# Quantised attention, self part: which engine divides the softmax rows and which one rounds the output

### What is the reference?

```python
def _div_clamp_fp8(x, scale):
    y = jnp.clip(x.astype(jnp.float32) / scale, -FP8_MAX, FP8_MAX)
    y = y.astype(jnp.bfloat16).astype(jnp.float32)
    return _fp8_roundtrip(y)

def _gqa(q, k, v):
    scale = 1.0 / np.sqrt(q.shape[-1])
    scores = jnp.einsum('bsghd,btgd->bghst', q, k) * scale
    p = jax.nn.softmax(scores, axis=-1)
    return jnp.einsum('bghst,btgd->bsghd', p, v)
...
core = _gqa(q, k, v).reshape(b, s, nh * d)
...
catq = _div_clamp_fp8(cat, proj_smooth)
return jnp.einsum('bsi,oi->bso', catq, wproj) * (proj_in_scale * proj_w_scale)
```

### Which lines change?

`divide_beside=True` is passed for the self part alone. GpSimd then multiplies the rows by the inverted sums, and VectorE runs the two instructions of `finish` right after `prepare` of the same pair. The cross part keeps the old assignment.

```diff
+    def divide(engine, t):
+        for s in range(segments):
+            part = probs[:, t % 3, s * W:(s + 1) * W]
+            engine.tensor_scalar(part, part, sums[:, t % 4, s:s + 1], None, ALU.mult).then_inc(divided, 1)
...
                     nc.vector.reciprocal(sums[:, t % 4, :], sums[:, t % 4, :]).then_inc(inverted, 1)
-                    dve.wait_ge(inverted, t + 1)
-                    for s in range(segments):
-                        part = probs[:, t % 3, s * W:(s + 1) * W]
-                        nc.vector.tensor_scalar(part, part, sums[:, t % 4, s:s + 1], None, ALU.mult).then_inc(divided, 1)
+                    if not divide_beside:
+                        dve.wait_ge(inverted, t + 1)
+                        divide(nc.vector, t)
                 if i >= 5 and (i - 4) % tiles_per_out == 0:
                     j = (i - 4) // tiles_per_out - 1
                     dve.wait_ge(out_read, j + 1)
                     if j >= 2:
                         dve.wait_ge(finished, j - 1)
                     prepare(dve, j)
+                    if divide_beside:
+                        if j >= 1:
+                            dve.wait_ge(finished, j)
+                        finish(dve, nc.vector, j).then_inc(finished, 1)
...
         def _(pool):
+            if divide_beside:
+                for t in range(tiles):
+                    pool.wait_ge(inverted, t + 1)
+                    divide(nc.gpsimd, t)
+                return
...
-                def finish(pool, j):
+                def finish(engine, issue, j):
...
-                    pool.wait_ge(grid_ready, j + 1)
-                    nc.gpsimd.tensor_tensor(shifted[:], low, grid, ALU.add).then_inc(rounding, 1)
-                    pool.wait_ge(rounding, j + 1)
+                    engine.wait_ge(grid_ready, j + 1)
+                    issue.tensor_tensor(shifted[:], low, grid, ALU.add).then_inc(rounding, 1)
+                    engine.wait_ge(rounding, j + 1)
...
-                    return nc.gpsimd.tensor_tensor(dst, shifted[:].rearrange("p (h t) -> p h t", h=2),
-                                                   grid.rearrange("p (h t) -> p h t", h=2), ALU.subtract)
+                    return issue.tensor_tensor(dst, shifted[:].rearrange("p (h t) -> p h t", h=2),
+                                               grid.rearrange("p (h t) -> p h t", h=2), ALU.subtract)
...
-                                   load_more=load_cross if n == NH - 1 else None)
+                                   load_more=load_cross if n == NH - 1 else None, divide_beside=True)
```

More of the change, by code:

```diff
@@ L2393, in attention_rows @@
 def attention_rows(nc, g, mem, name, tiles, segments, score, product, evacuate, prepare, finish, tiles_per_out,
-                   project_out, add_out, load_more=None):
+                   project_out, add_out, load_more=None, divide_beside=False):
     W = SK // segments
@@ L2508, in _ @@
                         pool.wait_ge(finished, j)
-                    finish(pool, j).then_inc(finished, 1)
+                    finish(pool, nc.gpsimd, j).then_inc(finished, 1)
 def quantized_attention(nc, g, quant):
```

### What did one profiled run look like?

How to read it: one execution, slowest core, us unless ns; L and a number is a source line. 1 busy time by engine, 2 the same in 40 slices (tenths; PEclk the granted TensorE clock), 3 DMA queues, 4 the chain that set the end, 5 groups by cost and what they waited for, 6 DMA issues and landing times. The chain is left out here.

```text
span 2143.7 us, 28141 instructions
## 1 busy us (share of the span) xinstructions
PE 1883.4 (88%) x9865; PEld 1081.0 (50%) x9892; DVE 1174.4 (55%) x2307; ACT 968.7 (45%) x2071; POOL 630.9 (29%) x685
## 2 busy tenths in 40 slices
PE   4996578988978999898999999999989999968976
PEld 1432336745423573585347753377643666533443
DVE  6748235935436793792666635666420132357847
ACT  3665124623328673572626635266421122234766
POOL 6314127502517341241512221222213034114101
PEclk9999888998999999999999999999988999988998
DMA  8820331002010000101000000000021433153200
GB/s 152 141 89 1 84 116 34 13 32 122 0 39 0 1 1 1 60 1 59 1 1 1 1 1 1 0 1 1 1 101 70 179 121 145 65 172 111 68 2 20
DMA packets 46294, 107.77 MB, mean 50 GB/s; under 512 B 9628, under 2 KB 28841, under 8 KB 40998
## 3 DMA queue, kind: packets, MB, share of 16 engines
q1 hardware_dynamic: 43084, 97.11, 15.2%
q0 software_dynamic: 3072, 8.87, 1.3%
HBM read 75.30 MB, written 21.07 MB: 45 GB/s over the span
## 5 line engine op out<-in xcount | busy, mean ns | idle before, releaser
L2758 PEld LDWEIGHTS bank<-qa_cross_probs_t,qa_vx 128*128 128x128 f32 x1024 | 123.9, 191 | 84.9 <-ACT qa_cross_probs_t L2494 84.9
L2486 ACT ACTIVATE qa_cross_probs<-bank,qa_cross_neg_max 128x512 f32<-128x512 f32 x128 | 88.2, 689 | 155.6 <-DVE qa_cross_neg_max L2455 155.4
L2758 PE MATMUL bank<-qa_cross_probs_t,qa_vx 128*128 128x128 f32 x1024 | 145.6, 285 | 4.8 <-ACT qa_cross_probs_t L2494 4.8
L2455 DVE TENSOR_REDUCE qa_cross_neg_max<-bank 128x1 f32<-128x512 f32 x128 | 88.5, 691 | 96.3 <-PE bank L2752 92.7
L2752 PE MATMUL bank<-qa_kx,qa_qx 128*128 128x512 f32 x256 | 130.6, 594 | 3.5 <-PEq L49 3.5
L2572 POOL TENSOR_TENSOR qa_cross_shifted<-qa_cross_low,qa_cross_grid 128x512 f32<-128x512 bf16 x32 | 36.9, 1154 | 256.6 <-DVE qa_cross_grid L2565 256.6
L406 DVE TENSOR_REDUCE ca_neg_max<-bank 128x2 f32<-128x1024 f32 x64 | 77.6, 1222 | 30.9 <-PE bank L330 30.8
L2065 ACT ACTIVATE f_hid<-bank,f_b 128x320 f32<-128x320 f32 x64 | 33.8, 528 | 131.7 <-PE bank L1994 131.7
L406 DVE TENSOR_REDUCE ia_neg_max<-bank 128x2 f32<-128x1024 f32 x64 | 77.5, 1221 | 21.7 <-PE bank L330 21.7
L2005 PE MATMUL bank<-f_w,f_hid 128*128 128x256 f32 (+1 forms) x384 | 88.9, 384 | 0.5 <-ACT f_hid L2065 0.5
L2486 ACT ACTIVATE qa_self_probs<-bank,qa_self_neg_max 128x256 f32<-128x256 f32 x128 | 59.5, 470 | 56.3 <-DVE qa_self_neg_max L2455 56.3
(11 more groups left out here) (556 smaller groups left out, 4430.8 us busy)
## 6 DMA issues: line engine op xcount, KB each, us to landing
f_w<-in_f_w SPq DMA_DIRECT2D x21, 1024.0 KB, 7.5
ca_k<-ca_k_parts SPq DMA_DIRECT2D x48, 128.0 KB, 5.0
ia_k<-k_scratch SPq DMA_DIRECT2D x8, 768.0 KB, 7.1
f_w<-in_f_w SPq DMA_DIRECT2D x1, 3840.0 KB, 18.7
ca_q<-ca_q_parts SPq DMA_DIRECT2D x48, 64.0 KB, 4.8
key_windows<-la_rows SPq DMA_DIRECT2D x12, 256.0 KB, 3.7
k_scratch<-f_w SPq DMA_DIRECT2D x4, 768.0 KB, 4.2
ia_q<-q_scratch SPq DMA_DIRECT2D x8, 384.0 KB, 5.7
```

The costliest lines, as they stand in the source:

```text
L2455: nc.vector.tensor_reduce(neg_max[:, i % 4, :], score_bank(i)[:].rearrange("p (s w) -> p s w", w=W), AX.X, ALU.max, negate=True).then_inc( ...
L2486: nc.scalar.activation(probs[:, i % 3, cols], score_bank(i)[:, cols], ACT.Exp, bias=neg_max[:, i % 4, s:s + 1], accum_out=sums[:, i % 4, s ...
L2758: last = nc.tensor.matmul(bank[:, kk * P:(kk + 1) * P], vx[:, b * KC + c, h // 2 * HD:(h // 2 + 1) * HD], probs_t[:, c, :], start=(c == 0) ...
```

### What were the times without the change?

| | before |
|---|---|
| median of 3 runs | 2149.98 us |
| the profiled execution: its own time / span in the trace | 2145.52 us / 2143.7 us |
| TensorE busy over the span | 1883.4 us (88%) |
| VectorE busy | 1174.4 us (55%) |
| ScalarE busy | 968.7 us (45%) |
| GpSimd busy | 630.9 us (29%) |
| first half's tiles, window 726 to 838 us: TensorE / VectorE / ScalarE / GpSimd busy | 105.41 / 76.28 / 66.83 / 36.97 us of 112 |

### What did the forecast say?

VectorE's loop over the odd maximum, 5.4 us, was to become the bound, the pair taking about 5.5 us. Some 27 pairs gave +17.5 us, the halves' ends -2 us: sum +15 us, 2165 us, range 2153 to 2175 us.

### Faster or slower?

Run time went up by 1.1%.

The kernel became slower. It took 2173.14 us (median of four runs, 2168.42 to 2176.75) where the kernel before took 2149.7 us (four runs): a ratio of 1.0111, 95% interval 1.009 to 1.0132. The ratios in this document are worked out over the single runs and can differ a little from the quotient of the medians.

A forecast was written before the change was run, and what follows sets the result against it.

The forecast's parts named there:

- VectorE's order, not its load: Self attention: VectorE hardly idles, but add and subtract, 0.69 us each, come before the next odd maximum and lengthen its loop.
- The loop's size: VectorE's loop from odd maximum to odd maximum: 3.05 + 0.05 + 0.94 + 1.38 = 5.4 us, against 3.9 us in the old loop.
- The interference: Self attention: a divide on GpSimd may hold up VectorE's clamp, adding 0.1 us to the pair.
- the cost of a divide on GpSimd: Self attention: some 0.4 us each, taken as half of a 694 ns shape.
- the transposes have slack: Self attention: the transposes that wait for GpSimd's divides can wait, since these are short, some 0.4 us each.
- The count of pairs: Self attention: some 27 of 32 pairs in both halves feel the longer pair, +17.5 us.
- The 2 us that a shorter last rounding was to give back: End of each half: the last rounding is about 1 us shorter on VectorE, -2 us in all.
- The three misjudged terms: Self attention: 0.1 us for the held-up clamp, 27 of 32 pairs affected, and -2 us from the last roundings.
- The way to the other side: Self attention: pair drops 0.3 us to TensorE's need, -10 us over 32 pairs, 2140 us; faster by over 0.2%: 0.13.

### Why was the prediction right?

The main cause is VectorE's order. Moving the rounding's add and subtract to VectorE put 1.34 us in front of the maximum of every second tile, inside a loop that had 0.96 us of slack. The loop runs from that maximum over exponentials, copy and evacuation on ScalarE to clamp and grid, and back to the maximum; it became the bound, and a pair of tiles went from 4.87 to 5.64 us. The loop grew by 1.73 us: 1.34 for the two instructions and 0.45 because the stretch from the clamp to what follows it went from 0.86 to 1.31 us, less 0.06 elsewhere; the slack took 0.96 of it, and 0.77 us a pair were left. With the same instructions one place later in VectorE's order, behind the next maximum, the pair took 4.77 us and the self attention 162.1 us, against 185.7 us after the change and 161.5 us before. With the rounding on VectorE and the divides left there too, the stretch from clamp to add took 1.06 us and the pair 5.38 us: so 0.26 of the 0.77 us belong to GpSimd's divides running beside the clamp and the grid. That the other 0.51 us belong to the rounding's place is the loop's sum with 1.06 us in it; VectorE was nearly full in that run, so its 5.38 us alone would not show it.

Point by point:

- That VectorE's order, not its load, would decide: right. VectorE's busy time over the first half of the self attention fell from 70.80 to 59.01 us while the kernel got 23.4 us slower.
- The loop's size: forecast 5.4 us without interference from GpSimd's divides, measured 5.38 us with the divides put back on VectorE. That it fits so closely is in part luck, since small errors cancel: from maximum to the evacuation's end it was 2.96 us (3.05 taken), from clamp to add 1.06 us (0.94 taken), add and subtract up to the next maximum 1.33 us (1.38 taken).
- The interference, the time by which a divide on GpSimd holds up the clamp, was forecast at 0.1 us and was 0.26 us. The step that failed is the cost of a divide on GpSimd: 0.4 us was taken from half of a shape of 694 ns, and it measured 0.92 us. Four of them run on for 3.65 us, until 766.87 us, over the whole of the clamp and the grid (765.36 to 766.56 us). With only half of each row divided, 0.60 us apiece, the stretch from clamp to add shrank by 0.21 us and the pair by the same. That the transposes have slack for GpSimd's divides held all the same: with the rounding moved behind the next maximum the pair took 4.77 us with divides of 0.95 us (median).
- The count of pairs was too low: 27 of the 32 pairs of both halves were to feel it. From the first to the last maximum the halves grew by 12.5 and 11.9 us (723.6 to 796.2 and 890.4 to 963.5 before; 722.3 to 807.4 and 901.0 to 986.0 after), 24.4 us, which is about 32 times 0.77.
- The 2 us that a shorter last rounding was to give back at the ends of the halves weren't there. The output projection runs 20.88 us without a wait in both kernels, since it needs the last pair's rounding only near the end of each of its two parts; in the kernel before that rounding ended at 810.3 us, and the projection, begun at 804.09, did not stop for it.
- The three misjudged terms all pulled one way, so the time came out at 2173 us where 2165 was forecast. The mechanism and its sign held.
- The way to the other side, 10 us faster because each pair drops by 0.3 us to what TensorE needs, did not have that much to win: TensorE was busy for 4.73 of the 4.87 us before, so 0.14 us a pair, 4.5 us in all, is the most (worked out from these two). With the rounding moved out of the maximum's way and all divides off VectorE, the steady pair was 4.77 us, 0.10 less than before, and the self attention as a whole no shorter. What then ends every wait of the maximum is TensorE's scores, so the kernel before was already close to its second bound.

### What carries over to other kernels?

Before moving work to an engine that seems to have room, write down its in-order list and look at which instruction would stand behind the new work; then follow that instruction round through the other engines until it comes back, and add up the loop. A loop that isn't the bound today shows its slack as the difference between the period and its own sum (here 0.96 us), and the new work must fit in that, whatever the busy share says. The place within the list can matter more than the engine: here the same two instructions, put one step later, behind the maximum that others wait for, added 0.6 us to the self attention instead of 24.2 us.

### What did the runs show of the hardware that was not expected?

- A multiplication by one value per partition on GpSimd took 923 ns for 128x256 fp32 and 602 ns for 128x128, so about 2.5 ns a column and some 0.28 us fixed (worked out from the two). Another instruction of the same kind and type, with two arithmetic steps, took 694 ns for 128x512 before the change. Why the one-step form is the slower is left open. The Trainium skill ("GPSIMD Engine Reference", Engine selection) has one-input work on GpSimd "roughly line-rate"; the 923 ns here against 354 ns for the same shape on VectorE before the change do not bear that out.
- How much GpSimd holds VectorE up depends on what it runs. Beside the rounding's adds on GpSimd, VectorE's multiplications of 128x256 rose from 354 to as much as 1317 ns before the change, and at the end of the first half a clamp and a grid step of 0.29 us took 1.05 and 1.20 us (from 805.16 and 806.25 us). Beside the divides on GpSimd, its clamp and grid steps of 0.29 us took 0.29, 0.40 and 0.44 us, and the clamp (765.36 to 765.65 us) lay wholly inside one divide (765.02 to 765.94 us). The Trainium skill ("SBUF — State Buffer", Who interferes with whom) says of a VectorE instruction in a two-port mode that whoever issues first gets the ports shared with GpSimd for the whole instruction and that the other fully blocks. The 1317 ns and the 1.05 and 1.20 us come near to that, the 0.29 to 0.44 us of the same clamp and grid beside a divide do not, and the measurements decide; in which mode these instructions ran no run here shows.
- VectorE held GpSimd up as well: with the rounding behind the next maximum, two divides that ran beside the add and the subtract took 2.18 us instead of 1.85 us, and the subtract 0.85 instead of 0.69 us.
